# The first half's maxima taken from unpacked queries and keys, and packing through DRAM

### What does this kernel compute?

```python
# x: (16, 384, 32, 32); 12 heads of 32 channels, 1024 tokens an image
def attention(x, qkv_w, proj_w, proj_b):
    xt = x.reshape(B, C, N).transpose(0, 2, 1)
    q, k, v = split_heads(einsum('bnc,oc->bno', xt, qkv_w))
    attn = softmax(einsum('bhnd,bhmd->bhnm', q, k) * 32 ** -0.5, axis=-1)
    out = einsum('bhnm,bhmd->bhnd', attn, v)          # heads joined again
    return einsum('bnc,oc->bno', out, proj_w) + proj_b

x = x + attention(group_norm(x), ...)
x = x + depthwise_conv_11x11(group_norm(x), kernels_from_4_points(...))
```

### Which lines change?

- The first half (x = 0) takes its score tiles from `stage_q` and `stage_k` as they are. For each query tile and half of the keys, `staged_smax` issues three parts (hi hi, lo hi, hi lo) for four heads, each a product of 32 rows in its own group of the array's rows and into its own PSUM bank: twelve matmuls for four tiles, where four matmuls of 96 rows stood. All other halves are as before.
- Packing goes through DRAM: each stage is written out whole (`stage_out`), and comes back in three or six transfers that each hold four heads. SyncE issues all of them; ScalarE issues none. The next group's projections into the stages wait for the write-out and, once, for the staged products.
- All four heads' maxima of the first half are turned and placed together.
- The planner may also give out the two accumulators' banks in its first 50 us.
- The convolution's tent function moves from VectorE to GpSimd, `z` and the convolution's weights get memory of their own, and the second image's statistics come later in the order.

```diff
-HEADS_FIRST = 1
-
-FIRST_PACKED = ((0, 0), (1, 0), (0, 1), (1, 1), (2, 0), (2, 1), (3, 0), (3, 1))
+STAGED = MAX_UNITS // HG
+HEADS_FIRST = 0
 
 
 def unit(a, k):
 
     half, rest = divmod(k, MAX_UNITS)
+    if a == 0 and half == 0:
+        n, j = divmod(rest, HG)
+        return j, n % MT, n // MT
     n, tile = divmod(rest, MT)
-    j, keys = FIRST_PACKED[n] if a == 0 and half == 0 else divmod(n, QC)
+    j, keys = divmod(n, QC)
...
+LENT_BANKS, LENT_UNTIL = 2, 50.
...
+            banks = POOL_BANKS + LENT_BANKS * (now < LENT_UNTIL)
...
-                    if opens and (open_tiles.get(opens[0], 0) >= MOST[opens[0]] or min(free.values()) > now):
-                        continue
+                    if opens:
+                        kind_of, count = opens[0][0], len(opens)
+                        if open_tiles.get(kind_of, 0) + count > MOST[kind_of] + (count > 1) * HG:
+                            continue
...
-    put("DVE", ("tent",), 4., 6, [("consts_in",), ("max_copy", 0, HG - 1)])
+    put("DVE", ("radius",), .2, -60, [("consts_in",), ("qk_lo", 0, 3)])
+    put("POOL", ("tent",), 5., -40, [("radius",), ("proj_rest",)])
...
+            after += [("qk", a - 1, 3, CT - 1), ("staged", STAGED - 1)] + [("w_rest", n) for n in range(W_FIRST, len(W_PARTS))]
...
-                after += [job for j in range(HG) for job in all_packed(a - 1, j)]
+                after += [("stage_out", *job[1:]) for job in all_packed(a - 1)]
+            if i == 0 and a == 1:
+                after.append(("staged", STAGED - 1))
             put("ACT", ("qk_hi", a, i), .59, qk_due(a, i) - 1, after)
...
-        if a == 0:
-            for j, h in FIRST_PACKED:
-                for queue, to in (("SP", "q"), ("ACT", "k")):
-                    put(queue, ("pack_" + to, j, h), 1.95, qk_due(0, 3) + .1 * j, [("qk_lo", 0, 1 + 2 * h)], lag=LAND)
-            continue
-        for j in range(HG):
-            after = [("qk_lo", a, 3)] + ([("scores", STEPS * (a - 1) - 1, HG - 1)] if a >= 2 else [])
-            put("SP", ("pack", a, j), 3.9, qk_due(a, 3) + .1 * j, after, lag=LAND)
+        for _, _, to, h in all_packed(a):
+            last = 2 * h + "qk".index(to)
+            put("SP", ("stage_out", a, to, h), .65, qk_due(a, last), [("qk_lo", a, last)], lag=LAND + (.4 if a == 0 else 1.5))
+            after = [("stage_out", a, to, h)] + ([("scores", STEPS * (a - 1) - 1, HG - 1)] if a >= 2 else [])
+            put("SP", ("pack", a, to, h), 1.95, qk_due(a, last) + .1, after, lag=LAND + (.4 if a == 0 else 1.5))
...
-            if x == 0:
-                after = [("pack_q", j, 0), ("pack_k", j, keys)]
-            else:
-                after = all_packed(a, j)
-            put("PE", ("smax", a, k), tile, due, after, opens=("smax", a, k))
+            if x > 0:
+                after = all_packed(a) + [("staged", STAGED - 1)] * (a == 0)
+                put("PE", ("smax", a, k), tile, due, after, opens=("smax", a, k))
+            elif j == 0:
+                after = [("qk_lo", 0, 2 * keys + 1)]
+                put("PE", ("staged", n // HG), 3 * tile, due, after, opens=[("smax", 0, n + i) for i in range(HG)])
...
-    put("SP", ("load_convw",), .65, 60, [("pack", ALL - 1, j) for j in range(HG)], lag=LAND)
+            put("SP", ("load_x", 1, 0, True), .65, STATS_FROM + 10, [("xn_rest", 1, at)], lag=4.)
+
+
+    put("SP", ("load_convw",), .65, 60, [("stage_out", ALL - 1, "k", QC - 1)], lag=LAND)
...
+QK_DUE = (-60, -3, 12, 25, 40, 56)
+STATS_FROM = 8
...
-        stages = [sb("stage_q", [P, 2, TOK], F32R), sb("stage_k", [P, 2, TOK], F32R)]
...
+        operands = nc.dram_tensor("operands", (ALL, 2, P, 2, TOK), F32).ap()
...
+            stages = [early.enter_context(nc.sbuf_tensor(f"stage_{to}", [P, 2, TOK], F32R)) for to in "qk"]
...
+        z = sb("z", [P, Z_RING, BLOCKS, P])
+        weights_s = sb("weights_s", [P, 2 * TOK])
...
+        banks += [acc_o, acc_d]
...
-        def pack_first(e, to, j, h):
-
-            e.wait_ge(lo_ready, 2 * h + 2)
-            tokens = slice(h * QN, (h + 1) * QN)
-            for name, at, part in PLACES:
-                if name == to:
-                    src = stages[to == "k"][D * j:D * j + D, part, tokens]
-                    blocks = slice(D * at, D * at + D)
-                    dst = qp[blocks, 0, h, j, :] if to == "q" else kp[blocks, 0, j, tokens]
-                    e.dma_start(dst.bitcast(F32), src.bitcast(F32)).then_inc(packed_first[h][j], 16)
...
-            def pack_queries(j, h):
-                pack_first(sp, "q", j, h)
-
-            def pack(a, j):
-
-                sp.wait_ge(lo_ready, 4 * (a + 1))
+            def stage_out(a, to, h):
+
+                sp.wait_ge(lo_ready, 4 * a + 2 * h + "qk".index(to) + 1)
+                tokens = slice(h * QN, (h + 1) * QN) if a == 0 else slice(0, TOK)
+                done = staged_first[h][to] if a == 0 else staged[to]
+                sp.dma_start(operands[a]["qk".index(to), :, :, tokens],
+                             stages[to == "k"][:, :, tokens].bitcast(F32)).then_inc(done, 16)
+
+            def pack(a, to, h):
+
+                tokens = slice(h * QN, (h + 1) * QN) if a == 0 else slice(0, TOK)
+                if a == 0:
+                    sp.wait_ge(staged_first[h][to], 16)
+                else:
+                    sp.wait_ge(staged[to], 16 * a)
                 if a >= 2:
 
+                    sp.wait_ge(packed[to], packed_count(to) * (a - 1))
                     sp.wait_ge(st_full, STEPS * HG * (a - 1))
-                for to, at, part in PLACES:
+                done = packed_first[h][to] if a == 0 else packed[to]
+                for name, at, part in PLACES:
+                    if name != to:
+                        continue
+                    rows = operands[a]["qk".index(to), :, part]
                     blocks = slice(D * at, D * at + D)
-                    src = stages[to == "k"][D * j:D * j + D, part]
                     if to == "k":
-                        dst = kp[blocks, a % 2, j]
-                    else:
-                        dst, src = qp[blocks, a % 2, :, j, :], src.rearrange("d (h n) -> d h n", h=QC)
-                    sp.dma_start(dst.bitcast(F32), src.bitcast(F32)).then_inc(packed[j], 16)
+                        sp.dma_start(kp[blocks, a % 2, :, tokens].bitcast(F32),
+                                     rows[:, tokens].rearrange("(j d) n -> d j n", d=D)).then_inc(done, 16)
+                        continue
+                    for half in range(QC) if a > 0 else (h,):
+                        sp.dma_start(qp[blocks, a % 2, half].bitcast(F32),
+                                     rows[:, half * QN:(half + 1) * QN].rearrange("(j d) n -> d j n", d=D)).then_inc(done, 16)
...
-                if a == 0 and t < MT and keys == 0:
-                    pe.wait_ge(packed_first[0][j], PACKED)
-                else:
-                    wait_packed(pe, a, j)
+                wait_packed(pe, a)
                 ps = bank_of(pe, ("smax", a, k))
                 pe.matmul(ps[:], qp[0:3 * D, s, t // MT, j, t % MT * P:(t % MT + 1) * P],
                           kp[0:3 * D, s, j, keys * QN:(keys + 1) * QN], start=True, stop=True).then_inc(smax_full, 1)
+
+            def staged_smax(m):
+
+                tiles = [HG * m + j for j in range(HG)]
+                _, t, keys = unit(0, tiles[0])
+                pe.wait_ge(lo_ready, 2 * keys + 2)
+                for k in tiles:
+                    bank_of(pe, ("smax", 0, k))
+                for part, (q, k) in enumerate(((0, 0), (1, 0), (0, 1))):
+                    for j in range(HG):
+                        rows = slice(D * j, D * j + D)
+                        mm = pe.matmul(banks[BANK["smax", 0, tiles[j]]][:], stages[0][rows, q, t * P:(t + 1) * P],
+                                       stages[1][rows, k, keys * QN:(keys + 1) * QN], start=(part == 0), stop=(part == 2),
+                                       tile_position=(D * j, 0))
+                        if part == 2:
+                            mm.then_inc(smax_full, 1)
...
+                if u == 0 and POOL_BANKS in LAST_IN:
+                    wait_emptied(pe, LAST_IN[POOL_BANKS])
...
+                if w == 0 and POOL_BANKS + 1 in LAST_IN:
+                    wait_emptied(pe, LAST_IN[POOL_BANKS + 1])
...
-                    for j in range(HG):
-                        wait_packed(act, a - 1, j)
+                    for to in "qk":
+                        wait_staged(act, a - 1, to)
+                    if a == 1:
+                        act.wait_ge(smax_full, MAX_UNITS)
...
-                dve.wait_ge(smax_full, SMAX * a + k + 1)
+
+                dve.wait_ge(smax_full, k // HG * HG + HG if a == 0 and k < MAX_UNITS else SMAX * a + k + 1)
```

More of the change, by code:

```diff
@@ L222, in __init__, with put @@
         self.lanes, self.time = {}, {}
-    def put(self, engine, name, us, due, after=(), opens=None, frees=None, lag=None):
+    def put(self, engine, name, us, due, after=(), opens=(), frees=None, lag=None):
```

(106 more changed lines are left out.)

57 lines of the change are left out of this document (20 added, 37 removed).

### Where does the old version spend its time?

How to read it: one execution, slowest core, us unless ns; L and a number is a source line. 1 busy time by engine, 2 the same in 40 slices (tenths; PEclk the granted TensorE clock), 3 DMA queues, 4 the chain that set the end, 5 groups by cost and what they waited for, 6 DMA issues and landing times.

```text
span 557.5 us, 8411 instructions; the slowest of 8 cores (550.7 to 557.5 us)
## 1 busy us (share of the span) xinstructions
PE 520.5 (93%) x2705; PEld 323.4 (58%) x2705; DVE 394.4 (71%) x647; ACT 299.7 (54%) x521; POOL 367.0 (66%) x178
## 2 busy tenths in 40 slices
PE   0787999999999999999999999988999999989997
PEld 0675764555455544667654764335465554669997
DVE  3676997867767888655777687775878827885554
ACT  1611545857746666454655367653556667316850
POOL 5330266799979998998958759977899891510000
PEclk9997999999999999999999999999999999999999
DMA  8482270002900064030270021856132223163110
GB/s 231 129 224 50 62 166 2 1 21 59 208 22 1 22 142 106 1 116 19 55 173 22 2 76 59 188 163 194 47 105 77 79 78 105 54 198 118 39 39 38
DMA packets 37346, 48.64 MB, mean 87 GB/s; under 512 B 7288, under 2 KB 22840, under 8 KB 37304
## 3 DMA queue, kind: packets, MB, share of 16 engines
q1 hardware_dynamic: 35864, 46.37, 30.4%
q10 hardware_dynamic: 1440, 1.74, 1.4%
HBM read 19.50 MB, written 9.53 MB: 52 GB/s over the span
## 4 chain that ended last, share of the span: by engine, by line
PE 76%; DMA 7%; SPq 5%; ACTq 3%; DVE 3%; issue 3%; POOL 2%; ACT 1%; POOLq 0%; DVEq 0%
PE bank L981 15%; PE bank L1001 14%; PE acc_o L1013 14%; PE bank L1078 12%; PE bank L968 7%; PE bank L1097 4%; SPq L933 4%; PE bank L953 4%; ACTq L836 3%; PE acc_d L1030 3%; PE bank L1061 2%; DMA y_first<-in_x 2%; DMA stage_q<-chunks_out 1%; DMA den_flat<-rden 1%; DMA attn<-in_x 1%
## 5 line engine op out<-in xcount | busy, mean ns | idle before, releaser
L1435 DVE TENSOR_REDUCE halfmax<-bank 128x1 f32<-128x512 f32 x384 | 244.4, 682 | 75.6 <-PE bank L981 74.5
L774 POOL TENSOR_TENSOR probs<-probs 128x1024 f32<-128x1024 f32 x101 | 238.1, 2389 | 59.1 <-ACT probs L1219 48.5
L1219 ACT ACTIVATE probs<-bank 128x512 f32<-128x512 f32 x384 | 207.4, 601 | 114.1 <-PE bank L1001 106.9
L981 PE MATMUL bank<-kp,qp 96*128 96x512 f32 x384 | 158.8, 430 | 7.3 <-DVE halfmax L1435 2.6
L1001 PE MATMUL bank<-qp,kp 97*128 97x512 f32 x384 | 151.3, 417 | 2.4 <-ACT probs L1219 1.3
L981 PEld LDWEIGHTS bank<-kp,qp 96*128 96x128 f32 x384 | 71.8, 190 | 81.9 <-issue 58.6
L1013 PE MATMUL acc_o<-probs,v 128*32 128x512 f32 x768 | 102.3, 605 | 0.8 <-ACT probs L1219 0.8
L1001 PEld LDWEIGHTS bank<-qp,kp 97*128 97x128 f32 x384 | 71.4, 189 | 48.8 <-ACT probs L1219 18.2
L1078 PE MATMUL bank<-tent,stage_q 128*128 128x196 f32 (+5 forms) x384 | 75.0, 335 | 2.5 <-DMA stage_q<-chunks_out 2.5
L1078 PEld LDWEIGHTS bank<-tent,stage_q 128*128 128x128 f32 x384 | 64.4, 190 | 10.0 <-issue 5.0
L774 POOL TENSOR_TENSOR y_first<-y_first,probs 128x1024 f32<-128x1024 f32 x24 | 56.5, 2385 | 0.1
(11 more groups left out here) (95 smaller groups left out, 488.9 us busy)
## 6 DMA issues: line engine op xcount, KB each, us to landing
qp<-stage_q SPq DMA_DIRECT2D x60, 128.0 KB, 2.5
kp<-stage_k SPq DMA_DIRECT2D x60, 128.0 KB, 2.4
chunks_out<-repeats SPq DMA_DIRECT2D x24, 256.0 KB, 2.4
stage_q<-chunks_out SPq DMA_DIRECT2D x24, 256.0 KB, 2.7
y_first<-in_x SPq DMA_DIRECT2D x6, 512.0 KB, 6.2
rden<-den_small SPq DMA_DIRECT2D x11, 256.0 KB
attn<-in_x SPq DMA_DIRECT2D x4, 512.0 KB, 5.3
qp<-stage_q SPq DMA_DIRECT2D x24, 64.0 KB, 2.6
```

Of the source, the lines that this page charges most:

```text
L774: e.tensor_tensor(total, before, probs[:, u % PROB_RING, heads, :], ALU.add).then_inc(done, 1)
L981: pe.matmul(ps[:], qp[0:3 * D, s, t // MT, j, t % MT * P:(t % MT + 1) * P], kp[0:3 * D, s, j, keys * QN:(keys + 1) * QN], start=True, stop ...
L1219: act.activation(probs[:, u % PROB_RING, j, :], banks[BANK["scores", u, j]][:], ACT.Exp, scale=SCALE).then_inc(exp_done, 1)
L1435: dve.tensor_reduce(halfmax[:, half, col, keys:keys + 1], banks[BANK["smax", a, k]][:], AX.X, ALU.max).then_inc(smax_read, 1)
```

### How long did it take before?

| what | before |
|---|---|
| time, median of 3 (us) | 559.76 (559.39 to 562.56) |
| profiled execution, its time (us) | 559.34 |
| its span, slowest core (us) | 557.5 |
| TensorE busy | 520.5 us (93%) |
| VectorE busy | 394.4 us (71%) |
| ScalarE busy | 299.7 us (54%) |
| GpSimd busy | 367.0 us (66%) |
| chain of work that ended last | TensorE 76%, DMA 7%, SyncE's queue 5%, ScalarE's queue 3% |
| VectorE, reduction of one score tile to its maxima (L1435), 384 times | 682 ns each |
| TensorE, `smax` matmul (L981), 384 times | 158.8 us in all |
| DMA issues qp<-stage_q and kp<-stage_k | 60 each of 128 KB, 24 each of 64 KB |

### What happened to the run time?

Slower: a run takes 6.3% more time than it did.

The changed kernel took 596.18 us (median of 4, 593.04 to 598.48) beside 561.16 us for the kernel before in the same series: a ratio of 1.0631, 95% interval 1.0555 to 1.0708. It is slower by 6%, where 553.0 us and at most 559.5 us were forecast. On eight cores some executions of any kernel are slower as a whole: medians here count them (573.03 us is one of the four of the kernel before, whose other three have the median of 559.76 us), ratios and their intervals do not.

A forecast was written before the change was run, and what follows sets the result against it. In the first 61 us TensorE was taken as scarce but not fed. 7.8 us recovered plus 1.9 us saved minus 3 us gave 6.7 us off 559.8 us: predicted 553.0 us, range 547.5 to 559.5 us.

The forecast's parts named there:

- 1 us for GpSimd later: Later in the kernel, GpSimd near its limit may take another 1 us, counted against the gain.
- The first 61 us lose 7.8 us, which the change recovers: First 61 us: 6.3 us lost to TensorE's idle pieces and low clock, 1.5 us to gaps; 7.8 us recovered.
- TensorE's hole and the low clock of 42 to 57 us: TensorE idle 2.0 and 0.9 us from 42 us, clock 0.66 and 0.71 from 46 to 57 us: 6.3 us lost.
- the net gain there: First half: 7.8 us recovered plus 1.9 us saved, minus 3 us of costs, gives 6.7 us.
- Saved work there moves the end one for one: TensorE is nearly always busy after 61 us, so time saved before then shortens the whole kernel equally.
- Twelve narrow products take 3 x 0.23 us instead of 4 x 0.23 us: First half's score products: four row groups overlap, saving 1.9 us over eight sets.
- Maxima start at 26.2 us: First half: maxima start directly at 26.2 us, run at VectorE's pace for 22 us, rows placed near 53 us.
- the early exponentials: First half: exponentials run from 53 to 54 us instead of 60.7 us, 6 to 7 us earlier.
- The rival that was named: First half: row groups do not overlap, 14.6 us more work, about 567 us; slower by over 1% given 0.10.

### Why was the prediction wrong?

**The main cause.** The prediction costed only the first 61 us (and 1 us for GpSimd later) and gave the new packing of the five later groups no term at all. That is the step that failed. The packing through DRAM moves 5 MB a group instead of 3 MB, and issues the last 3 MB in 6 us instead of 16 to 18 us. The transfer engines were then busy throughout (share 0.99 at 198 GB/s), packed keys (512 KB a transfer) landed 14.7 us after their issue where 2.4 us were measured before (128 KB a transfer), and an 8 KB transfer of the softmax denominators issued behind them took 12.9 us to be of use. The order of all engines is fixed at build time by a plan that counts 1.95 us of queue and 3.7 us of lag for one of the two packing jobs of a group, so engines stopped at jobs whose data was not there: TensorE idled 29.0 us more and was busy 10.1 us longer, with granted clocks of 0.58 to 0.83 in the worst stretches. With the later groups packed as before, the changed kernel took 558.16 us, a ratio of 1.000; with the DRAM packing alone put into the kernel before, it took 600.94 us, a ratio of 1.077.

**Order or bytes.** With the same transfers, and only the planner's figure for a packing job raised from 1.95 to 9 us (5 us in the first group), the time was 566.67 us, a ratio of 1.011 (1.005 to 1.017) instead of 1.063. So about four fifths of the loss, 7 to 9 tenths by the interval, came from an order that counted on early data, and nearly one fifth is left to the transfers themselves or to what is still misjudged (in that run's chain, 10.7, 4.0 and 14.7 us still stand at the last group's write to DRAM, the convolution's weights and the last group's keys). How that fifth divides was not tried. Nor did any run part the burst of issues, the 2 MB more, the way through DRAM and the wait of every head for all nine transfers from one another. That the small transfer merely stood behind others in SyncE's queue is excluded: issued by ScalarE on its own queue it took 13.5 us, and the kernel 598.35 us.

**"The first 61 us lose 7.8 us, which the change recovers."** The loss was read rightly, and it was recovered, though not on the way that was forecast (see the maxima below). With later packing put back, TensorE's hole and the low clock of 42 to 57 us were gone (1.1 us of idle time remained from 50 to 57 us), and the first half's denominators were issued 9.0 us earlier than before (8.4 us averaged over the cores). The forecast had 6.7 us for the net gain there. In the full change this lead was gone at the same mark on the slowest core (104.9 us against 104.7 us; 1.9 us were left averaged over the cores): 3.3 us at 54 us and 3.5 us at 90 us were spent waiting where products of packed operands came next, and more at the mean clock of 0.83 from 90 to 100 us.

**"Saved work there moves the end one for one."** This failed even without the DRAM packing of later groups. Between the slowest cores of the pair of traces, the lead of 9.0 us at the first of the eleven issues of denominators became 7.2 us at the last of them and 4.1 us at the end, where the denominators' way through two transfers (4.06 and 6.39 us) came onto the chain. Averaged over eight cores it went from 8.4 us to 4.7 and 3.6 us, so most was lost between the first and the last issue; what took it stays open. In the timed runs the average core was 2.4 us faster than before (550.9 against 553.3 us), but the slowest core only 0.6 us, and the time as a whole changed by 0.0%, plus or minus 0.2%.

**"Twelve narrow products take 3 x 0.23 us instead of 4 x 0.23 us."** The row groups do overlap: four products of 0.39 us each start within 0.01 us of one another. But a set of twelve took 0.91 to 1.03 us (0.97 us back to back), and four wide products take about 0.94 us. Of the 1.9 us of saved work next to nothing came. Within a set the first pass took 0.33 to 0.43 us and the other two 0.22 or 0.23 us, so 0.1 to 0.2 us a set is lost at its first pass. The Trainium skill, page "TensorEngine Tiling (Array Packing)", section "Tiling Modes", says that changing the tiling mode drains the engine. The trace does not single that out: a set that stood right behind another narrow set took 0.97 us, those between full-size products 0.91 and 1.03 us.

**"Maxima start at 26.2 us."** The first tile was reduced at 29.46 us. The order placed the second half's projections ahead of the first narrow products, which began at 28.13 us, when those projections were done. All rows were placed only from 60.3 us on, not near 53 us, since the transpose stood in TensorE's order behind products that waited for packed operands; with later packing put back it was still 58.1 us. The lead of 9.0 us came without the early exponentials that the forecast rested on: they began at 62.1 us there, against 60.7 us before. That the lead came out near the forecast is thus partly luck. What had grown was the work that TensorE got done in the meantime, other work among it: busy 27.8 of 29 us from 28 to 57 us, all at full clock, against 24.5 us before, 10.1 us of them at a clock of 0.66 to 0.71.

**The rival that was named.** The way to the other side was put in row groups that do not overlap. The time did end on that side, for another reason, which the diff showed: a DRAM write and a wait for it ahead of every packing. The rival's own sum was also too low. The 1.9 us of saved work could not be had without overlap, so 4.8 us and not 6.7 us stand against 14.6 us more, and the time would be 559.8 + 14.6 - 4.8 = 569.6 us, not 567 us.

### What carries over to other kernels?

Fewer and larger transfers brought no gain in an order tuned to slow issue. Here 24 issues of 0.6 us had spread 3 MB over 16 to 18 us, and the small transfer right behind them was of use within 3.5 us; behind nine issues in 6 us it took 12.9 us. How much of that is the burst and how much the 2 MB more was not tried. When data takes a new way, count its bytes on every leg, and look at what else needs the transfer engines in that window, also far from where the change is meant to act. In a kernel whose order is fixed by estimates, a changed path needs its estimate measured and put in, before it is judged; here that estimate, 9 us (5 us in the first group) in place of 1.95 us, was worth about 30 us.

### What did the runs show of the hardware?

An 8 KB transfer issued 3 to 4 us behind a burst of 3 MB took about 13 us to be of use, on the same queue (12.9 us) and on another engine's queue (13.5 us), with a load of 512 KB issued beside it both times; over the eleven transfers of this kind the median landing took 1.4 us. Four products of 32 rows in four row groups into four banks start within 0.01 us and run 0.39 us each, yet a set of three such passes takes 0.91 to 1.03 us, about as much as four products of 96 rows (0.94 us). TensorE's stop of 8.9 us up to 156.9 us left a mean granted clock of 0.58 from 150 to 160 us, so the lower of the two levels (1.2 of 2.4 GHz) for most of that stretch, and the first products after the stop were spaced 0.43 us where 0.23 us is usual.
